# Batch loop of a four-stage graph network: residuals added in PSUM, x1 and x2 kept transposed, scores of four heads from row tiles

## The edit

- The first norm is scaled only by its inverse deviation (`z1`); ScalarE applies gamma, beta and relu while it evicts the turned tile, and GpSimd adds x in transposed form, from `Tring`, which a further DMA fills. x1 exists only transposed, in four buffers.
- `wo` and `w2` turn the kept x1T or x2T into the PSUM bank, and the product accumulates on it (`start=False`); the bias of `wo` is a bfloat16 matmul of three split rows. VectorE's norms read PSUM.
- Four heads' scores come from float32 matmuls over 32 partitions each, at partition offsets 0, 32, 64 and 96, straight from `QK`. The copies and `Stack` are gone.
- The four heads have a bank each (`Hd`), in which scores are made, masked, and later the turned exponentials put. The next item's scores wait for the evictions of all four.
- The reciprocal sums are spread by eight matmuls with a broadcast weight.
- The lists of steps are new, the special cases at the end (`FIRST`) are empty, and the late parts of the first stage are placed at other steps.

```diff
+            def x1(b, par):
+                g.wait_ge(act["x1t"], b + 1)
...
+                g.tensor_tensor(x1T[b % KEPT][:], r1T[par][:], Tring[:, b % (2 * RING)], ALU.add).then_inc(pool["x1"], 1)
...
-                g.tensor_tensor(n1[par][:], n1[par][:], bcast(row["L0_gnn_be1"][:]), ALU.add).then_inc(pool["f1"], 1)
...
-                g.tensor_tensor(x1b[par][:], x1[par][:], bcast(row["L0_gnn_bo"][:]), ALU.add)\
...
-            def rrep_(b, par):
...
-            def px2(b, par):
...
-                chain.link(g.tensor_tensor(x2b[:], n2[par][:], bcast(row["L0_gnn_g2"][:]), ALU.mult))
-                g.tensor_tensor(x2b[:], x2b[:], bcast(be2b[:]), ALU.add).then_inc(pool["x2b"], 1)
...
-                a.activation(x1T[:], Hb[:, 0:N], ACT.Copy).then_inc(act["x1t"], 1)
+                a.activation(r1T[par][:], Hb[:, 0:N], ACT.Relu, bias=col["L0_gnn_be1"][:, 0:1],
+                             scale=col["L0_gnn_g1"][:, 0:1]).then_inc(act["x1t"], 1)
...
-            def S(h):
-                def step(b, par):
-                    wait_copies(pt, stack_in[par][h], b)
-                    wait_bank(sb_before[h % 2], SB_FREED[h % 2], f"S{h}", b)
-                    for j in range(J):
-                        mm = pt.matmul(Sb[h % 2][:, j * N:(j + 1) * N],
-                                       Stack[par][0:COPIES * HD, h, 0, j * P:(j + 1) * P],
-                                       Stack[par][0:COPIES * HD, h, 1, :], start=True, stop=True)
...
+            def S(b, par):
+                pt.wait_ge(act["qk"], b + 1)
+                for h in range(HEADS):
+                    wait(pt, act_PT[h], b)
+                for j in range(J):
+                    for h in range(HEADS):
+                        heads = QK[par][h * HD:(h + 1) * HD]
+                        mm = pt.matmul(Hd[h][:, j * N:(j + 1) * N], heads[:, 0, j * P:(j + 1) * P], heads[:, 1, :],
+                                       start=True, stop=True)
+                mm.then_inc(pe["S"], 1)
...
-                    pt.transpose(Ob[:, N + j * P:N + (j + 1) * P],
-                                 rrep[:, j, :, :].rearrange("p h d -> p (h d)"), ident[:])
+                    for h in range(HEADS):
+                        pt.matmul(Ob[h * HD:(h + 1) * HD, N + j * P:N + (j + 1) * P],
+                                  rinv[par][:, h, j:j + 1].broadcast_to([P, HD]), ident[:], start=True, stop=True,
+                                  skip_group_check=True)
...
-                product(Ob, cut(oT), w["L0_gnn_Wo"][:]).then_inc(pe["wo"], 1)
+                for j in range(J):
+                    o = Ob[:, j * P:(j + 1) * P]
+                    pt.transpose(o, x1T[b % KEPT][:, j * P:(j + 1) * P], ident[:])
+                    pt.matmul(o, ones16[:], bo16[:], start=False, stop=False, skip_group_check=True)
+                    mm = pt.matmul(o, oT[:, j * P:(j + 1) * P], w["L0_gnn_Wo"][:], start=False, stop=True,
+                                   skip_group_check=True)
+                mm.then_inc(pe["wo"], 1)
...
+                    pt.transpose(Wb[par][:, j * P:(j + 1) * P], x2T[b % KEPT][:, j * P:(j + 1) * P], ident[:])
                     for c in range(HC):
                         mm = pt.matmul(Wb[par][:, j * P:(j + 1) * P], hT[par][:, c, j * P:(j + 1) * P], W2[:, c, :],
-                                       start=(c == 0), stop=(c == HC - 1))
+                                       start=False, stop=(c == HC - 1), skip_group_check=True)
...
-                wait(d, dve["x1"], b - 1)
-                for j in range(J):
-                    e = d.scalar_tensor_tensor(n1[par][:, j, :], u1[par][:, j, :], rs[0][:, j:j + 1], row["L0_gnn_g1"][:],
-                                               ALU.mult, ALU.mult)
...
-                d.scalar_tensor_tensor(x1[par][:], n1[par][:], 0.0, Xring[:, b % (2 * RING)], ALU.max, ALU.add)\
...
+                d.tensor_tensor(z1[par][:], u1[par][:], rs[0][:].unsqueeze(2).broadcast_to([P, J, D]), ALU.mult)\
...
-                d.tensor_tensor(QK[par][:, 1::2, :], Hb[:].rearrange("p (a n) -> p a n", a=2),
-                                QK[par][:, 0::2, :].bitcast(F32), ALU.subtract).then_inc(dve["lo"], 1)
...
-                d.tensor_tensor(u2[par][:], two(Ob), x1b[par][:], ALU.add).then_inc(dve["u2"], 1)
...
-                stats(1, u2[par], dve["st2"])
+                stats(1, two(Ob), dve["st2"])
...
-                d.tensor_tensor(u3[par][:], two(Wb[par]), x2b[:], ALU.add).then_inc(dve["u3"], 1)
...
-                stats(2, u3[par], dve["st3"])
+                stats(2, two(Wb[par]), dve["st3"])
```

More of the change, by code:

```diff
@@ L26 @@
 HC = 2
-COPIES = 3
 RING = 4
+KEPT = 4
 SQUARINGS = 15
@@ L73 @@
 LATE_PAIRS = B // 2 - EARLY
-LATE_TURNS = {("x1t", 0): 2, ("v", 0): 2, ("x1t", 1): 1, ("S1", 0): 1, ("P0", 0): 1, ("P1", 0): 1, ("x1t", 2): 1}
-LATE_SUMS = {("rs1", 1): 1, ("f1", 1): 1, ("rs1", 2): 2, ("f1", 2): 1, ("x1b", 0): 2, ("x1b", 1): 1}
 ORDER_A = {
[18 rows of a table removed]
[L99 to L105, removed]
[15 rows of a table added]
+LATE = {
+    "PE": {("x1t", 0): 1, ("qk", 0): 1, ("qk", 1): 1, ("P2", 0): 1, ("x1t", 2): 1, ("qk", 2): 1, ("PV", 0): 1,
+        ("x1t", 3): 1, ("P3", 1): 1},
+    "ACT": {("x1t", 0): 1, ("v", 0): 1, ("qk", 1): 1, ("S0", 0): 1, ("x1t", 2): 1, ("qk", 2): 1, ("S3", 1): 1,
+        ("x1t", 3): 1, ("qk", 4): 1},
+    "POOL": {("rs1", 2): 1, ("x1", 2): 3, ("rs1", 4): 2, ("rs1", 5): 2}}
+FIRST = {}
 CHAIN = ["z", "zt", "n5", "yt", "qk", "s", "v", "p", "pv", "wo", "g", "n6", "a0", "u0", "u1", "a1"]
@@ L216, in build @@
         W2, V2 = (m.rearrange("p (c n) -> p c n", c=HC) for m in (W2, V2))
-        W1g = sb("W1g", [P, HC * P])
         b1g = sb("b1g", [P, HC])
-        be2b = sb("be2b", [P, D])
+        shift2 = sb("shift2", [P, 1])
+        ones16 = sb("ones16", [P, P], BF16)
+        bo16 = sb("bo16", [P, D], BF16)
+        split = sb("split", [P, D], BF16)
         cmean = sb("cmean", [P, 2])
@@ L280, in tiles @@
             return sb(name, [P, J, D], dt, scope=sa)
-        u1, n1, u2, u3, u4 = ([tiles(f"{k}_{i}") for i in range(2)] for k in ["u1", "n1", "u2", "u3", "u4"])
+        u1, z1, u4 = ([tiles(f"{k}_{i}") for i in range(2)] for k in ["u1", "z1", "u4"])
         sq1 = tiles("sq1")
[L283 to L287, removed]
+        r1T = [sb(f"r1T{i}", [P, N], scope=sa) for i in range(2)]
+        x1T = [sb(f"x1T{i}", [P, N], scope=sa) for i in range(KEPT)]
+        QK = [sb(f"QK{i}", [P, 2, N], scope=sa) for i in range(2)]
         V = [tiles(f"V{i}") for i in range(2)]
@@ L290, in build @@
         rsum = [sb(f"rsum{i}", [P, HEADS, J], scope=sa) for i in range(2)]
-        rinv = sb("rinv", [P, HEADS, J], scope=sa)
-        rrep = sb("rrep", [P, J, HEADS, HD], scope=sa)
-        Ex = [sb(f"Ex{i}", [P, J, N], scope=sa) for i in range(2)]
+        rinv = [sb(f"rinv{i}", [P, HEADS, J], scope=sa) for i in range(2)]
+        Ex = [sb(f"Ex{i}", [P, J, N], scope=sa) for i in range(HEADS)]
         Rs = sb("Rs", [P, N], scope=sa)
         oT = sb("oT", [P, N], scope=sa)
-        x2b = tiles("x2b")
         n2 = [tiles(f"n2_{i}") for i in range(2)]
-        x2T = sb("x2T", [P, N], scope=sa)
+        x2T = [sb(f"x2T{i}", [P, N], scope=sa) for i in range(KEPT)]
         hT = [sb(f"hT{i}", [P, HC, N], scope=sa) for i in range(2)]
@@ L327, in build @@
         bank = [ctx.enter_context(nc.psum_tensor(f"bank{i}", [P, 512], F32)) for i in range(8)]
-        Sb, Pb, Wb = bank[0:2], bank[2:4], bank[4:6]
+        Hd, Sb, Pb, Wb = bank[0:4], bank[0:2], bank[2:4], bank[4:6]
         Ob, Hb = bank[6], bank[7]
@@ L426, in u_bank @@
             return Ob if k < EARLY else Wb[0]
[L429 to L432, removed]
+        HB_FREED = {"x1t": act["x1t"], "qk": act["qk"], "v": act["v"], "x2t": act["x2t"], "agg": act["agg"]}
+        WB_FREED = {"w1": act["gelu"], "w2": dve["t4"], "l1": act["l1"]}
         block = ctx.enter_context(nc.Block())
@@ L461, in ldx @@
                 wait(sp, pool["xb3"], b + 2 - 2 * RING)
-                wait(sp, dve["x1"], b + 2 - 2 * RING)
+                wait(sp, pool["x1"], b + 2 - 2 * RING)
                 slot = b // 2 % RING
+                sp.dma_start(Tring[:, 2 * slot:2 * slot + 2].rearrange("p b n -> p (b n)"),
+                             t["xT"][:, b * N:(b + 2) * N]).then_inc(xin_in[slot], 16)
                 sp.dma_start(Xring[:, 2 * slot:2 * slot + 2].rearrange("p b j d -> p (b j) d"),
                              t["x"][b:b + 2].rearrange("b (j p) d -> p (b j) d", p=P)).then_inc(xin_in[slot], 16)
-            def q(h):
-                def step(b, par):
[L469 to L477, removed]
+            bodies("SP", {"ldx": ldx})
             for s in range(STREAMS):
@@ L492, in _ @@
             g.memset(minus[:], -1.0).then_inc(s_eye, 1)
-            g.wait_ge(s_eye, 6)
+            g.memset(ones16[:], 1.0).then_inc(s_eye, 1)
+            g.memset(bo16[:], 0.0).then_inc(s_eye, 1)
+            g.wait_ge(s_eye, 8)
```

(115 more changed lines are left out.)

83 lines of the change are left out of this document (29 added, 54 removed), and 33 rows, old and new, of the table ORDER_A.

## What the kernel has to compute

```python
def L0(x, L, adjacency, ...):
    xp = einsum('mn,bnf->bmf', L_norm, x)
    h = relu(layernorm(xp @ Wc + bc, g1, be1))
    x1 = h + x
    q, k, v = heads(x1 @ Wq), heads(x1 @ Wk), heads(x1 @ Wv)
    scores = einsum('bhnd,bhmd->bhnm', q, k) / sqrt(hd)
    attn = softmax(where(adjacency > 0, scores, -1e9))
    o = merge(einsum('bhnm,bhmd->bhnd', attn, v)) @ Wo + bo
    x2 = layernorm(x1 + o, g2, be2)
    m = gelu(x2 @ W1 + b1) @ W2 + b2
    return layernorm(x2 + m, g3, be3)
x = layernorm(x + L0(x, ...))
x = layernorm(x + L1(x, ...))   # A_hat product, W1, batch norm, relu, W2, batch norm
x = layernorm(x + L2(x, ...))   # one-head attention
x = layernorm(x + L3(x, ...))   # two graph products, LSTM over windows of 1 to 4
```

## The kernel as it stood

| | before |
|---|---|
| median of 3 runs (lowest to highest) | 678.61 us (676.87 to 683.0) |
| the profiled execution, its time | 678.71 us |
| its span on the slowest core | 676.9 us (8 cores: 672.0 to 676.9) |
| busy over the span: PE (TensorE matmul) | 554.3 us, 82% |
| DVE (VectorE) | 485.7 us, 72% |
| ACT (ScalarE) | 449.0 us, 66% |
| POOL (GpSimd) | 321.8 us, 48% |
| chain that ended last, by engine | DVE 30%, PE 27%, ACT 17%, issue 14%, POOL 11% |
| mean granted TensorE clock of that core | 0.961 of full speed |

### Its profile

The page is one execution under the profiler, slowest core; times in us unless marked ns, Lnnn a source line. Parts: engine busy times, 40 slices in busy tenths (PEclk is TensorE's granted clock), DMA queues, the critical chain, the costliest instruction groups (busy, mean ns, idle before and its releaser), DMA issues.

```text
span 676.9 us, 13356 instructions; the slowest of 8 cores (672.0 to 676.9 us)
## 1 busy us (share of the span) xinstructions
PE 554.3 (82%) x3542; PEld 442.4 (65%) x3542; DVE 485.7 (72%) x1815; ACT 449.0 (66%) x1211; POOL 321.8 (48%) x577
## 2 busy tenths in 40 slices
PE   4999887798888888888887888898855595989993
PEld 3899786566666666666676776676643242776883
DVE  4423438989899999999999999988865346573435
ACT  1443368878878878878878878888742671617552
POOL 1212533676775776676676766665564003130001
PEclk9999899989999999999999999999999697889987
DMA  8910123232322331322322422421100000000001
GB/s 195 324 35 1 47 62 97 61 90 59 73 76 59 87 79 45 98 63 61 99 63 58 100 63 55 100 57 47 45 0 2 0 0 0 1 1 0 1 1 31
DMA packets 38330, 39.57 MB, mean 58 GB/s; under 512 B 6768, under 2 KB 33136, under 8 KB 37616
## 3 DMA queue, kind: packets, MB, share of 16 engines
q1 hardware_dynamic: 38256, 38.72, 22.3%
HBM read 13.00 MB, written 0.52 MB: 20 GB/s over the span
## 4 chain that ended last, share of the span: by engine, by line
DVE 30%; PE 27%; ACT 17%; issue 14%; POOL 11%; DVEq 1%; POOLq 0%; ACTq 0%
PE bank L1119 6%; PE bank L1038 5%; ACT Ex L681 4%; DVE bn L1265 4%; PE bank L880 4%; POOL rs L517 4%; DVE bank L1331 4%; DVE n L1379 3%; DVE u L1389 3%; PE bank L849 3%; ACT L719 2%; ACT L716 2%; DVE bnH L1404 2%; ACT hT L716 2%; PE bank L909 2%
## 5 line engine op out<-in xcount | busy, mean ns | idle before, releaser
L681 ACT ACTIVATE Ex<-bank,nmax 128x256 f32<-128x256 f32 x256 | 119.8, 480 | 24.8 <-DVE nmax L1331 24.2
L1331 DVE CUSTOM_DVE_ANT_0 bank<-bank,MaskBias 128x256 f32<-128x256 f32 x256 | 102.3, 441 | 11.1 <-PE bank L944 10.1
L693 ACT ACTIVATE PTs<-bank 128x512 f32<-128x512 f32 x128 | 75.9, 606 | 19.1 <-PE bank L956 18.2
L956 PE MATMUL bank<-ident,Ex 128*128 128x128 f32 x512 | 72.7, 274 | 6.3 <-ACT Ex L681 2.7
L517 POOL TENSOR_TENSOR rs<-ve,nhalf 128x2 f32<-128x2 f32 x104 | 73.4, 706 | 8.2
L944 PE MATMUL bank<-Stack 96*128 96x256 f32 x256 | 65.8, 338 | 5.2 <-ACT Ex L681 3.6
L956 PEld LDWEIGHTS bank<-ident,Ex 128*128 128x128 f32 x512 | 58.6, 141 | 11.4 <-ACT Ex L681 9.8
L681 ACT ACTIVATION_READ_ACCUMULATOR Ex<-bank,nmax 128x1 f32 x256 | 53.9, 210 | 0.0
L516 POOL TENSOR_TENSOR ve<-mv,eps 128x2 f32<-128x2 f32 x104 | 20.5, 197 | 67.0 <-DVE mv L1268 66.1
L944 PEld LDWEIGHTS bank<-Stack 96*128 96x128 f32 x256 | 41.6, 190 | 13.1 <-issue 10.9
L1265 DVE BATCH_NORM_STATS2 bn<-u 128x6 f32<-128x128 f32 x192 | 46.7, 285 | 2.8
(11 more groups left out here) (235 smaller groups left out, 1444.7 us busy)
## 6 DMA issues: line engine op xcount, KB each, us to landing
Stack<-QK SPq DMA_DIRECT2D x384, 64.0 KB, 2.0
Xring<-in_x SPq DMA_DIRECT2D x16, 256.0 KB, 3.2
Hall<-in_xT SPq DMA_DIRECT2D x1, 2048.0 KB, 22.5
weights<-in_weights SPq DMA_DIRECT2D x1, 1152.0 KB, 13.5
Hall<-in_xT SPq DMA_DIRECT2D x1, 1024.0 KB, 16.2
Wih<-in_L_gnn_WihT SPq DMA_DIRECT2D x1, 1024.0 KB, 24.9
Whh<-in_L_gnn_WhhT SPq DMA_DIRECT2D x1, 1024.0 KB, 27.2
Hall<-in_xT SPq DMA_DIRECT2D x1, 768.0 KB, 10.3
```

The costliest lines, as they stand in the source:

```text
L681: e = a.activation(Ex[h % 2][:, j, :], Sb[h % 2][:, j * N:(j + 1) * N], ACT.Exp, scale=-1.0, bias=nmax[:, h, j:j + 1], accum_out=rsum[par] ...
L693: a.activation(PTs[par][:, :, h, :], Pb[h % 2][:].rearrange("p (k n) -> p k n", k=J), ACT.Copy)\
L956: mm = pt.transpose(Pb[h % 2][:, k * N + j * P:k * N + (j + 1) * P], Ex[h % 2][:, j, k * P:(k + 1) * P], ident[:])
L1331: e = d.tensor_tensor_reduce(o, o, MaskBias[:, j, :], -1.0, LARGEST, ALU.add, ALU.min, nmax[:, h, j:j + 1])
```

## On the chip

Change in run time: -4.7%.

The changed kernel takes 646.86 us (median of 4 runs, 645.85 to 649.52) against 680.81 us beside it (676.87 to 710.65). In some executions the cores of one die have a lower granted clock than the others and the time is some per cent longer, as in the 710.65 us; ratios, differences and the medians of the experiments leave these out. The ratio is 0.9529, 95% interval 0.9499 to 0.9558: 4.7% faster, or 32 us of 678.6. The profiled execution took 649.52 us, with a span of 647.5 us on its slowest core, core 4, where the page of before shows core 0 with 676.9 us.

The account below looks back on a forecast made before the run. The prediction took VectorE to bound the batch loop, the limit then moving to PE and ScalarE together; 678.6 - 38 (1.2 us on 32 items) + 4 (end of loop) = 645 us, with 620 to 676 holding it 8 times in 10.

Parts of the forecast that it names:

- VectorE is the limit before: Batch loop: VectorE, busy 112.3 of 120 us, bounds the old kernel; its work falls from 11.9 to 9.7 us an item.
- GpSimd loses about four passes and is no limit: Batch loop: GpSimd, working 8.7 us an item before, loses about four passes and does not limit the time.
- PE: scores at 0.8 us an item and four turns, near 10.7 us in all: Batch loop: overlapping row tiles cut scores from 2.0 to 0.8 us; four added turns cost 1.1; PE stays near 10.7.
- ScalarE keeps its 10.4 us: Batch loop: ScalarE's work stays 10.4 us an item, so the limit moves to PE and ScalarE together.
- 11.5 us an item, 38 us saved: Batch loop: an item falls from 12.7 to 11.5 us, 1.2 saved on each of 32 items, 38 us.
- a tenth of slack: Batch loop: the slack that such lists of steps leave, counted in the expected 11.5 us an item.
- the 4 us for the end of the loop: End of loop: losing its special order, with a pipeline one step deeper, was estimated to cost 4 us.
- The counter-argument: Scores: shared banks and non-overlapping row tiles stretch an item to 13.1 us, kernel about 691; slower by over 1%: 0.11.
- The first half: Shared bank of each head: the next item's scores wait for all four evictions.
- The second half: Scores: if row tiles do not overlap, eight matmuls of about 0.39 us precede every round, against 2.0 us before.

## Review

### Why the prediction was right, and where it was wrong

The forecast was 645 us and the kernel took 646.9, faster as forecast and inside the range. The main cause of the gain is that VectorE and GpSimd have less to do in the batch loop. The kernel before, with nine passes of those two engines cut to slivers and all else kept (its old scores, DMA copies, banks and lists), took 649.0 us, a ratio of 0.955 to the kernel before, where the whole change has 0.953. With four passes of VectorE alone cut it took 666.0 us. So of 30 us, 12 came with these cuts on VectorE and 18 more when five passes of GpSimd were cut too. GpSimd's passes were not cut alone, so this split holds for that order only. In the other direction, unread additions on VectorE brought the changed kernel to 663.3 us, and with additions on GpSimd too it took 692.9.

- **VectorE is the limit before.** Right, as far as it went: it was busy for 94% of the stretch. Its work was forecast to fall from 11.9 to 9.7 us an item; it fell to 9.5. But the forecast put the whole saving, 38 us, down to VectorE. Cutting 1.3 us an item off it alone brought 12 us; no run took the full 2.4 us off VectorE alone.
- **"GpSimd loses about four passes and is no limit."** This is the step that failed: the sum gave GpSimd's removed passes no effect on the time. GpSimd was busy for 68%, which looked like room. Yet cutting five of its passes, about 2.5 us an item, took the kernel from 666.0 to 649.0 us. What the traces show of the way is that VectorE's own passes became shorter, 0.96 us an item in all (a normalising pass from 514 to 340 ns, another from 655 to 457, a pass over two tensors from 706 to 491), while the item became 0.6 us shorter (396.8 to 377.7 us for 32 items). VectorE's waits for GpSimd's roots did not become shorter: 16.5 us in 330 with only VectorE's passes cut, 17.3 with GpSimd's cut too. So the likelier account is that GpSimd's passes lengthened VectorE's; no run lengthened or shortened those alone, and how much of the 18 us came that way stays open.
- **PE: scores at 0.8 us an item and four turns, near 10.7 us in all.** Mis-sized. The 0.8 us are a quarter of eight matmuls of 0.39 us. But the attention product, from which the overlap was read, also has eight matmuls an item in the code, and its row counts 16 records for them that take 1.1 us; the same reading gives 1.1 for the scores, and they took 1.15. The turns took 1.1 as said. The sum left out the bias matmuls, 0.44, and the spread of the reciprocal sums, 0.64 instead of 0.41. PE came to 11.4 us an item. (The terms add up to more, 11.8, because the busy times of matmul rows overlap.) The time hardly felt it: with the turns and the bias matmuls left out, 1.5 us an item, the kernel took 643.0 us, 3.9 us less.
- **ScalarE keeps its 10.4 us.** It went to 10.8, because two evictions now take two operands of one column each: 575 and 568 ns instead of 383 for a copy. The Trainium skill, "ScalarE: Activation LUTs", section "What ACT_TABLE_LOAD costs", gives about 93 ns for each such operand. Twice that, an estimate from this page, is 186 ns, and the rows show 185 to 192. With both made plain copies the kernel took 639.4 us, 7.5 us less, so ScalarE now sets most of the pace.
- **11.5 us an item, 38 us saved.** Measured were 11.8 us an item over the loop and 28 us. The 11.5 us were to be PE's 10.7 us with a tenth of slack, but a tenth on 10.7 makes 11.8 us, and a total near 654 us. That 11.8 would have met the item's time is luck too, as PE works 11.4 us in a steady item of 12.0, with a twentieth of slack. The forecast of the total stayed close because two other terms erred the other way. The start of the loop came 5.2 us earlier, which the sum did not have. What moved it isn't shown: the kernels with the old lists start at 81 to 83 us and the changed one at 77.7, but the changed kernel with additions on both engines, or with the copies put back, also starts at 82.6 and 83.1. And the 4 us for the end of the loop did not come: that stretch takes 37.4 us before and 37.5 after. That the total came within 2 us is therefore luck: misses that cancel.
- **The counter-argument** named the shared bank of each head and row tiles that do not overlap. The first half does not bite: in the changed kernel the score matmuls wait 0.6 us in 330 for the evictions. Nor did the depth of a bank for each head gain anything on VectorE's side: with the maxima held to two heads' depth the time was 645.8 us. The second half is real as a price, and was put too low: with scores over 128 rows they took 3.65 us an item and not 3.1, the item 14.0 us and not 13.1, and a core with a clock of 0.973 spanned 713 us where 691 was forecast. The tiles overlap, so it wasn't paid.

Two things stay open. One is how much the DMA copies cost the kernel before. Put back into the changed kernel they cost 29 us, but part of that came from their place behind a wait for the ring of x; and the kernel before reached 649.0 us with all of them in place. The other is what the new scores, banks and lists are worth. The changed kernel with plain copies on ScalarE, 639.4 us, is 9.6 us faster than the kernel before with both engines relieved, which has the plain copies too, so about that much may be theirs.

### What to carry to other kernels

An engine that is busy for two thirds of a software-pipelined loop can still cost it time. Before its passes are taken as free, compare the mean time of one and the same instruction of the busiest engine with these passes and without them; here 514 ns became 340. Test it by cutting passes to slivers with every wait kept: on each engine alone, then on both (the cut on GpSimd alone is missing here). When several engines stand near 90%, taking work off and putting it on are not alike: 1.5 us an item off PE brought 3.9 us in all, and 2.5 us an item on PE made each item 2.2 us longer. And when a new matmul is priced by the row of another, divide the row by the items and not by the matmuls in the code, as its records can be twice as many.

### What the runs showed of the hardware

- Four float32 matmuls of 256 columns over 32 partitions each overlap: the eight matmuls of an item, 16 records, take 1.15 us; over 128 partitions the same eight take 3.65 us.
- GpSimd's and VectorE's additions with two SBUF inputs slow each other: VectorE's of 512 columns took 688 ns, and 974 ns with GpSimd's beside it; of GpSimd's four of 256 columns two took 826 and 851 ns, the other two 724 and 730.
- VectorE's pass of 256 columns over two tensors in SBUF took 706 ns, and 491 ns once five of GpSimd's passes were cut.
- Each DMA of 56 KB between partitions of SBUF holds the issuing queue for 0.60 us (one of twelve for 1.43 us), and the last lands 2.0 us after its issue, so twelve of them, one behind another, take near 10 us.
